# Starting the first expert blocks after four routed groups, with a new block list for almost every group

## What was changed

`BEFORE` goes from 6 to 4, so groups 4 and 5 are routed in the loop over blocks, and every later group 15 blocks later in that loop: the last one, group 19, is picked at step 112 instead of 97. ScalarE's copies out of the landing buffer are spread over three groups, five each, where they were spread over five, three each. The high and low parts of the weights of the eight experts are made four at a time in groups 2 and 3, where it was two at a time in groups 2 to 5. `PARTS` becomes (3, 15), (5, 29), (6, 36), (7, 44), (8, 51), (9, 59), (10, 65), (11, 72), (12, 80), (13, 87), (14, 95), (15, 101), (16, 108), (17, 116), (18, 123), (19, 131), (20, 152), which is 17 entries by this formula. The second list is made by the general rule in the loop, as group 4 is now routed there.

```diff
-BEFORE = 6
+BEFORE = 4
 LANDING = 8
-PARTS = ((3, 15), (5, 29), (8, 50), (10, 65), (13, 86), (15, 101), (18, 123), (GROUPS, BLOCKS))
+PARTS = (*((n, sure_blocks(n)) for n in (3, *range(5, GROUPS))), (GROUPS, BLOCKS))
...
                 if 0 < g < BEFORE:
-                    for n in range(3 * g + 2, 3 * g + 5):
+                    for n in range(5 * g, 5 * g + 5):
                         first_copy_x(ro, act, n)
                 for e in range(EXPERTS):
-                    if 2 + e // 2 == g:
+                    if 2 + e // 4 == g:
                         high_w(e)
...
                 for e in range(EXPERTS):
-                    if 2 + e // 2 == g:
+                    if 2 + e // 4 == g:
                         low_w(e)
...
                 if s + 3 < BLOCKS:
                     block_split(ex, dve, s + 3)
-                if s < 4:
-                    table(1, 1 + s)
```

## The program it belongs to

```python
t = t + _L0_ffn_ref(_ln_t(t), Wg, W1, W2)      # t: 9216 tokens x 128

def _L0_ffn_ref(x, Wg, W1, W2):                # 8 experts, each token goes to its best 2
    router_logits = jnp.einsum('bsd,de->bse', x, Wg)
    top_logits, top_idx = jax.lax.top_k(router_logits, 2)
    top_w = jax.nn.softmax(top_logits, axis=-1)
    combine = jnp.sum(jax.nn.one_hot(top_idx, E) * top_w[..., None], axis=-2)
    ...
    for e in range(8):
        h = jax.nn.silu(xt @ W1[e]) @ W2[e]    # 128 -> 512 -> 128
        out = out + combine[:, e:e + 1] * h
```

## Where the time went without the edit

| what | value |
|---|---|
| median time | 1393.38 us |
| profiled execution: its own time, its span | 1397.74 us, 1395.9 us |
| busy in the span: TensorE, VectorE, ScalarE, GpSimd | 78%, 68%, 46%, 53% |
| scatters of routed rows in this layer | 160, mean 987 ns, last start 556.3 us |
| scatters of answers in this layer | 152, mean 992 ns, 272.1 to 651.2 us |
| landing copy of the last group, on ScalarE | starts at 256.11 us, 0.64 us |
| then on ScalarE: two halves of weights, normalise, tanh | 1.13 us, 1.63 us, 0.19 us |
| VectorE: low part of two experts' weights | 1.28 us |

### Its profile

The page is one execution under the profiler, slowest core; times in us unless marked ns, Lnnn a source line. Parts: engine busy times, 40 slices in busy tenths (PEclk is TensorE's granted clock), DMA queues, the critical chain, the costliest instruction groups (busy, mean ns, idle before and its releaser), DMA issues. The chain is left out here.

```text
span 1395.9 us, 27083 instructions
## 1 busy us (share of the span) xinstructions
PE 1089.8 (78%) x6193; PEld 861.0 (62%) x6193; DVE 944.4 (68%) x3778; ACT 640.4 (46%) x1375; POOL 736.3 (53%) x719
## 2 busy tenths in 40 slices
PE   1499422599999998996599797799798699999920
PEld 0499421488887877895355454455464588888810
DVE  6766343587676666654757767768766799999954
ACT  1465335355554543443335645646545355545510
POOL 0333336577777777544602663564554766666610
PEclk9999755699999999998699999899899699999965
DMA  9233253222223225222500220220111333333369
GB/s 214 76 107 105 36 176 93 71 71 78 77 72 81 76 69 166 80 63 79 162 12 16 57 65 18 56 68 17 28 27 37 83 99 90 92 91 88 93 174 252
DMA packets 100979, 119.20 MB, mean 85 GB/s; under 512 B 29041, under 2 KB 81712, under 8 KB 99950
## 3 DMA queue, kind: packets, MB, share of 16 engines
q1 hardware_dynamic: 68031, 70.36, 19.6%
q0 software_dynamic: 20928, 40.15, 9.6%
q10 hardware_dynamic: 11887, 7.12, 1.9%
HBM read 67.55 MB, written 46.27 MB: 82 GB/s over the span
## 5 line engine op out<-in xcount | busy, mean ns | idle before, releaser
L627 POOL DMA_INDIRECT routed<-r_xn,r_slot x160 | 173.1, 1082 | 205.0 <-DVEq L616 162.0
L1125 POOL DMA_INDIRECT routed<-r_xn,r_slot x160 | 157.9, 987 | 78.8 <-issue 59.7
L1960 PE MATMUL c_pz<-c_c,down 116*120 116x512 f32 (+1 forms) x392 | 194.1, 611 | 0.0
L1239 POOL DMA_INDIRECT answers<-c_x x152 | 150.7, 992 | 81.0 <-ACT c_x L1232 52.0
L1588 POOL DMA_INDIRECT answers<-c_c x152 | 145.6, 958 | 79.3 <-issue 72.5
L1223 PE MATMUL r_ps_xy<-w,c_x 128*128 x1216 | 165.7, 280 | 23.2 <-DVE e_xl L1180 22.8
L1223 PEld LDWEIGHTS r_ps_xy<-w,c_x 128*128 128x128 f32 x1216 | 148.7, 193 | 32.0 <-issue 31.3
L1213 DVE COPY c_x<-r_ps_ht 128x512 f32<-128x512 f32 x152 | 104.4, 687 | 66.3 <-PE r_ps_ht L1205 63.8
L1934 PE MATMUL c_py<-c_xh,gl 121*116 121x512 f32 (+1 forms) x196 | 121.4, 619 | 29.9 <-DVE c_xl L2063 28.0
L2073 DVE SCALAR_TENSOR_TENSOR c_c<-c_a 116x1024 f32<-116x1024 f32 (+1 forms) x60 | 76.3, 1272 | 70.3 <-ACT c_a L2018 68.8
L1232 ACT ACTIVATE c_x<-r_ps_xy,c_x 128x128 f32<-128x128 f32 x152 | 55.8, 367 | 147.0 <-PE r_ps_xy L1223 143.7
(11 more groups left out here) (257 smaller groups left out, 2852.6 us busy)
## 6 DMA issues: line engine op xcount, KB each, us to landing
answers<-answers SPq DMA_DIRECT2D x32, 480.0 KB, 7.2
c_c<-routed SPq DMA_DIRECT2D x159, 66.0 KB
c_w<-in_w SPq DMA_DIRECT2D x26, 393.8 KB, 3.8
c_x<-routed SPq DMA_DIRECT2D x152, 66.0 KB
routed<-r_xn,r_slot POOLq DMA_INDIRECT x320, 2.4
c_x<-in_xh SPq DMA_DIRECT2D x4, 1170.0 KB
w1l<-in_w SPq DMA_DIRECT2D x2, 2048.0 KB, 11.2
out<-x ACTq DMA_DIRECT2D x16, 240.0 KB, 5.2
```

The source lines that it names most:

```text
L627: ro.nc.gpsimd.indirect_dma_start(ro.xs, bass.IndirectOffsetOnAxis(ap=ro.slot[0:px, q, c:c + 1], axis=0), ro.xn[0:px, q, k, t, :], None).t ...
L1125: ro.nc.gpsimd.indirect_dma_start(ro.xs, bass.IndirectOffsetOnAxis(ap=ro.slot[0:px, q, c:c + 1], axis=0), ro.xn[0:px, q, k, t, :], None).t ...
L1239: ex.nc.gpsimd.indirect_dma_start(ex.ys, bass.IndirectOffsetOnAxis(ap=ex.dest[:, slot:slot + 1], axis=0), ex.y[:, slot, :], None).then_inc ...
L1960: ins = nc.tensor.matmul(ps_z[q % 3][0:rows, :], r.down[0:PPX, m * TPX:m * TPX + rows], c[0:PPX, p % R, :], start=p == ROWS * q, stop=p == ...
```

## Timing with the edit

Run time went up by 0.7%.

The changed kernel takes 1403.30 us (median of six runs, 1402.39 to 1407.16), the kernel before 1393.62 us beside it (median of six, 1392.78 to 1397.52). The ratio is 1.007 with a 95% interval of 1.0052 to 1.0089: slower, by 9.7 us of the medians. The profiled execution took 1402.83 us with a span of 1401.0 us.

A forecast was written before the change was run, and what follows sets the result against it. It took the landing of rows (SyncE's moves) to bound the front and GpSimd's scatters the loop. 1393.4 + 3 (front) + 10 (routed blocks) + 1 (lists and load) gave about 1407 us, range 1398 to 1418 us.

The forecast's parts named there:

- The moves set the front, and fewer routed groups do not shorten it: Ahead of the blocks: SyncE's 50 moves in 49.88 us set the pace; routing two groups fewer there frees nothing.
- The first product comes 3 us later: End of the front: tanh, first list and low weight halves follow the last copy; first product moves from 264.78 to about 268 us.
- the last copy stays near 256 us: Front: ScalarE's copy of the last group starts at 256.11 us, and the number of groups routed ahead does not change that.
- GpSimd is full where groups are routed: Loop over blocks: 223 scatters of 217.31 us, with 0.30 us of issue each, fill some 286 of 293 us.
- The 286 us that the prediction adds up for GpSimd: Loop with routing: GpSimd's 223 scatters of 217.31 us plus 0.30 us of issue each, out of 293 us.
- Fifteen more blocks with routing cost 10 to 11 us: Loop: sixteen scatters move in from the front; fifteen more blocks run with routing at 0.67 to 0.77 us extra each.
- 0.77 us a block: Loop: upper extra cost of routing per block, from 2.79 us with routing (293/105) against 2.02 us without (95/47).
- the 0.67 us beside it: Loop: lower end of the forecast extra cost of routing per block, 0.67 to 0.77 us.
- Nine finer lists and the factors' load, 1 us together: Loop: nine more lists, about 3 us of VectorE each, mostly fit beside GpSimd; 1 us allowed for them and the load.
- The way that the prediction named to the other side: Front: ScalarE's copies pace the moves; 15 us or more saved against 10 lost, about 1386 us; over 0.3% faster given 0.09.

## Review

### Why the prediction came out inside its range

The main cause of the measured 9.7 us: 16 scatters of two groups moved from the front, where GpSimd had idle time, into the loop over blocks, where it is full. Adding 16 such scatters to the old kernel on GpSimd alone, behind blocks 106 to 119 and with VectorE's long operations moved out of their way, lengthened blocks 105 to 145 from 82.7 to 89.0 us; the change lengthened them to 93.3 us, and to 89.5 us once the factors' load was put back to its old place. In the 40 us of blocks 105 to 120 GpSimd had 32 scatters, which fill them (30.42 us, and 0.30 us of issue for each), where before 29 us held 16. So of 10.6 us lost there, 6 to 7 us are the scatters and 3.8 us the load. The front gave 1.3 us back, counted from the start of the moves into the landing buffer (183.97 us before, 182.61 us after), which leaves 9.3 us at the last block. The whole profiled executions differ by only 5.1 us (1397.74 and 1402.83 us), because the changed kernel's moves began 1.4 us sooner and what follows the last block took 2.8 us less; that part took 738.5 to 744.8 us over all profiled kernels, and no row ties it to the change.

- **The moves set the front, and fewer routed groups do not shorten it: right.** The last landing copy still waits for its data. With one of five moves of each group left out, the first product came 12.8 us sooner; with five groups routed ahead and not four, it came at 265.54 against 264.80 us. SyncE's issuing and the moving itself were not told apart. The two groups taken off the front were hidden behind the moves.
- **The first product comes 3 us later: this step failed.** The chain from the end of the last landing copy to the first product did grow by about the forecast amount, from 8.03 to 11.55 us, because the tanh, the first list and four low weight halves now stand in it. But "the last copy stays near 256 us" was wrong: it ended 3.5 us sooner, and the first product stayed at 264.8 us. Of the 3.5 us, 1.4 us arose ahead of the last 60 moves, which began that much sooner, and 2.1 us in them: SyncE issued them in 67.24 us, where it took 68.90. The changed kernel with only the factors' load put back has the same front, and its moves began at 185.22 us; in both executions the moves took some 67.3 us, and counted from their start the first product came 1.4 to 1.5 us later than before and block 105 1.2 to 1.3 us sooner. That the first product comes later and block 105 sooner fits GpSimd setting the pace: its last scatters ahead of the blocks began 1.1 to 1.2 us sooner. What made the moves quicker stays open; 16 fewer scatters run beside them, but with 8 fewer (five groups routed ahead) the moves took 69.38 us.
- **GpSimd is full where groups are routed: right.** All eight kernels run from block 5 to block 105 at 2.65 to 2.67 us a block, whatever lists they make. (The 286 us that the prediction adds up for GpSimd are 284 us by its own terms; nothing hangs on it.)
- **Fifteen more blocks with routing cost 10 to 11 us: the mechanism was right, the size too large.** The prediction took 0.77 us a block from averages (293 us over 105 blocks, 95 us over 47); the 0.67 us beside it stood on no row. The averages held two things that are no price of routing: in the first the filling at the start (28.5 us from 264 us to the answers of block 5, with the last scatters of the front among them), and in the second the quick emptying of answers that were waiting, five blocks in 6.5 us just after block 105. The steady rates of the kernel before are 2.65 us with routing and 2.14 us without (blocks 125 to 145: 42.85 us over 20), so 15 blocks cost 7.6 us by them. Measured were 6.3 to 6.8 us.
- **Nine finer lists and the factors' load, 1 us together: the lists were right, the load was mis-sized.** The lists alone gave a ratio of 1.000 (0.9982 to 1.0019). The load cost 3.8 us, by blocks 105 to 145 of one execution with the load put back. The prediction saw that it now comes close ahead of its use, but the cost was not there: nothing waited for the factors. The load kept the scatter of an answer from landing (6.3 us at the longest, where 2.2 us is the median), VectorE waited 6.11 us for that, and TensorE lost the lead on GpSimd with which it would have come out of the routed blocks: blocks 120 to 145 took 53.9 us, where they took 49.1 us with the load put back. After standing 4.94 us TensorE was also slower for a while: its granted clock was 0.51 of full speed from 596 to 598 us, the lower of its two levels (1.2 and 2.4 GHz), where it was 1.00 with the load put back.

So the total fell within 4 us of the forecast partly by luck: the front was put some 4 us too high as block 105 shows it, the routed blocks about 4 us too high, the load some 3 us too low, and the last error took back a part of the others. The way that the prediction named to the other side, moves paced by ScalarE's copies, did not happen: the moves were issued at about 1 us each before (50 in 49.88 us) and 0.96 us after (49 in 47.11 us).

The Trainium skill's page "DMA: Bandwidth & Descriptors", section "SWDGE vs HWDGE vs iDMA", says that DMAs issued from GpSimd have their descriptors computed by GpSimd itself. The trace agrees in this: a scatter holds GpSimd for about 1 us, and takes 2.2 us from issue to landing at the median.

### What to carry to other kernels

Before work is moved from a prologue into a loop, find which engine sets the loop's pace and how much of that engine's work goes along; a prologue with idle engines may be the cheapest place for it, and if a transfer sets the prologue's length, taking work out of it gains nothing. Price the move by the steady rates of both regimes, and keep the filling and emptying of queues at the borders out of the averages. When a list or a table changes, look for everything else that takes its place from that list: here a large load moved with it, which cost nothing where GpSimd had work in hand and 3.8 us where it had run out.

### What the runs showed of the hardware that was not expected

- Scatters on GpSimd stretch beside long VectorE operations whose two inputs are in on-chip memory. The scatter that began at 585.85 us, while VectorE ran a 128x1624 operation from 585.44 for 1.84 us, took 2.22 us, where 0.96 to 1.00 us is usual; all three long operations did this in every kernel here, and the scatter beside each ended some 0.8 us after the operation (1.73 to 2.58 us long). The Trainium skill's page "SBUF — State Buffer", section "Who interferes with whom", says that such VectorE operations contend with GpSimd instructions that read this memory; the trace agrees, if the scatter reads its list of places there. Where GpSimd was full this cost 2.1 us of blocks 105 to 145 (91.1 and 89.0 us, one execution each); what it costs where GpSimd has idle time was not measured.
- While 2.8 MB of factors came in and the DMA engines were over 90% busy, the landing of a scatter went from 2.2 us to 6.3 us. The same load, issued behind block 101, made VectorE wait 4.52 us for an answer's landing without any loss that shows, and cost 3.8 us behind block 123.
